# A mixture-of-experts FFN moved, one expert per turn, into the loop of a top-k attention, on one core

## The edit

The stage of the experts is gone. Each expert is cut into six pieces (two halves of W1, two of W2, two of the scatter) that run in slots 0, 1, 3, 4, 5 and 6 of one turn of the first attention, each through `ring[2]`, on PE between the shifted scores of chunk 1 and the fourth score tile. ACT copies the pieces out of PSUM with the bias; gelu is computed as a polynomial on POOL, Tanh on ACT, and two more operations on POOL. POOL builds the weighted one-hot matrices and adds the scattered result to `ffn_out`, which `finish(0)` adds with one identity matmul for each of two chunks. The second half of the value sums on PE is moved ahead of the shifted scores of chunk 2 in every slot. W1 and W2 are single-buffered and loaded in the attention's loop.

```diff
@@ -159,23 +161,27 @@
         rden = sb("rden", [P, 2, QT])
 
 
+        wout = sb("wout", [P, CCH * D])
...
-        hT = E_lo[:, CCH * D:CCH * D + 2 * FFC * CAP].rearrange("p (s f c) -> p s f c", s=2, f=FFC)
-        W1b = E_hi[:, 0:2 * FF].rearrange("p (s f) -> p s f", s=2)
-        W2b = E_hi[:, 2 * FF:4 * FF].rearrange("p (s c d) -> p s c d", s=2, c=FFC)
         iota_i = E_hi[:, 4 * FF:4 * FF + SRC].bitcast(I32)
+        W1b = yT[:, 0, :]
+        W2b = yT[:, 1, :].rearrange("p (c d) -> p c d", c=FFC)
+        pre, poly, bent = qf, qr[:, 0, :], qr[:, 1, :]
+        summed = qr
+        hT = wout[:, SRC:SRC + FFC * CAP].rearrange("p (f c) -> p f c", f=FFC)
+        ffn_out = wout[:, 0:SRC]
+        out_e = sb("out_e", [P, 2, D])
+        at_w = sb("at_w", [P, 2])
         wg = sb("wg", [P, CCH, EXPERTS])
         wcol = sb("wcol", [P, CCH])
...
+        MOE_STEPS = 6
+        MOE_SLOT = {0: 0, 1: 1, 3: 2, 4: 3, 5: 4, 6: 5}
...
+                            if l == 0 and k == 0 and b == 0:
+
+                                wait(sp, s_mo, g * MOE_STEPS - MOE_STEPS + 2)
+                                load_w1(g)
+                            if l == 0 and k == 1 and b == 1:
+
+                                wait(sp, s_mo, g * MOE_STEPS - MOE_STEPS + 4)
+                                load_w2(g)
+
+
+            def load_w1(e):
                 w1 = a["L0_ffn_W1"][e:e + 1] if isinstance(e, int) else a["L0_ffn_W1"][bass.ds(e, 1)]
+                sp.dma_start(W1b, w1.rearrange("e d f -> (e d) f")).then_inc(s_W1, 16)
+
+            def load_w2(e):
                 w2 = a["L0_ffn_W2"][e:e + 1] if isinstance(e, int) else a["L0_ffn_W2"][bass.ds(e, 1)]
-                sp.dma_start(W1b[:, slot, :], w1.rearrange("e d f -> (e d) f")).then_inc(s_We[slot], 16)
-                sp.dma_start(W2b[:, slot, :, :],
-                             w2.rearrange("e (c p) d -> p (e c) d", p=P)).then_inc(s_We[slot], 16)
-
-            sp.wait_ge(s_const, 1)
-            for e in range(2):
-                load_expert(e, e)
+                sp.dma_start(W2b, w2.rearrange("e (c p) d -> p (e c) d", p=P)).then_inc(s_W2, 16)
+
+            load_w1(0)
+            load_w2(0)
...
-            with sp.Fori(1, EXPERTS // 2) as g:
-                for s in range(2):
-
-                    wait(sp, s_oe, 4 * g + 2 * s - 2)
-                    load_expert(2 * g + s, s)
...
+            pool.memset(ffn_out, 0.0)
+            pool.drain()
+
+            def curve(g, f2):
+
+                wait(pool, s_moc, g * MOE_STEPS + f2 + 1)
+                if f2 == 1:
+                    wait(pool, s_bent, g * 2 + 1)
+                pool.tensor_tensor(poly, pre[:, f2, :], pre[:, f2, :], ALU.mult)
+                pool.drain()
+                pool.tensor_scalar(poly, poly, CUBIC, 1.0, ALU.mult, ALU.add)
+                pool.drain()
+                pool.tensor_tensor(poly, poly, pre[:, f2, :], ALU.mult).then_inc(s_poly, 1)
+
+            def gelu(g, f2):
+
+                wait(pool, s_bent, g * 2 + f2 + 1)
+                pool.tensor_scalar(bent, bent, 1.0, 0.5, ALU.add, ALU.mult)
+                pool.drain()
+                pool.tensor_tensor(hT[:, 2 * f2:2 * f2 + 2, :].rearrange("p f c -> p (f c)"), bent, pre[:, f2, :],
+                                   ALU.mult).then_inc(s_hT, 1)
+
+            def places(g, c):
+
+                col = slice(2 * g + c, 2 * g + c + 1) if isinstance(g, int) else bass.ds(g * 2 + c, 1)
+                e = slice(g, g + 1) if isinstance(g, int) else bass.ds(g, 1)
+                wait(pool, s_moc, g * MOE_STEPS + 1)
+                pool.tensor_copy(at_w[:, 0:1], idx[:, c, e])
+                pool.tensor_copy(at_w[:, 1:2], wcol[:, col])
+                pool.drain()
+                pool.tensor_scalar(hot[:, c, :], iota[:, :], at_w[:, 0:1], at_w[:, 1:2], ALU.is_equal, ALU.mult) \
+                    .then_inc(s_hot, 1)
+
+            def add_up(g, h):
+
+                wait(pool, s_moc, g * MOE_STEPS + h + 5)
+                half = ffn_out[:, h * CH:(h + 1) * CH]
+                pool.tensor_tensor(half, half, summed[:, h, :], ALU.add).then_inc(s_added, 1)
...
                         lagged(3, numerators, (s - 3) % SLOTS)
+                        if s == 3 and not last:
+                            gelu(g, 1)
                         lagged(2, unchosen, 4)
                         lagged(2, unchosen, 5)
                         lagged(3, divide, g, s, 3)
                         values()
+                        if s == 1 and not last:
+                            curve(g, 0)
+                        if s == 2 and not last:
+                            gelu(g, 0)
+                            curve(g, 1)
+                        if s in (3, 4) and not last:
+                            places(g, s - 3)
+                        if s in (6, 7) and not last:
+                            add_up(g, s - 6)
                         lagged(2, unchosen, 6)
                         lagged(2, unchosen, 7)
                         lagged(1, unchosen, 0)
...
-            with act.Fori(0, EXPERTS // 2) as g:
-                for s in range(2):
-                    for f in range(FFC):
-                        act.wait_ge(s_h, g * 8 + s * 4 + f + 1)
-                        src = bank[f][:, 0:CAP]
-                        act.activation(hT[:, s, f, :], src, ACT.Gelu_apprx_tanh,
-                                       bias=b1_sb[:, bass.ds(g * (2 * FFC) + (s * FFC + f), 1)]).then_inc(s_ha, 1)
...
+                def expert(g, m):
+
+                    wait(act, s_mo, g * MOE_STEPS + m + 1)
+                    src = ring[2]
+                    if m < 2:
+                        if not isinstance(g, int) or g >= 1:
+
+                            wait(act, s_hT, g * 2 + m - 1)
+                        for f in range(2):
+                            col = 2 * m + f
+                            col = slice(FFC * g + col, FFC * g + col + 1) if isinstance(g, int) \
+                                else bass.ds(g * FFC + col, 1)
+                            n = act.activation(pre[:, m, f * CAP:(f + 1) * CAP], src[:, f * CAP:(f + 1) * CAP],
+                                               ACT.Identity, bias=b1_sb[:, col])
+                        n.then_inc(s_moc, 1)
+                    elif m < 4:
+                        act.copy(out_e[:, m - 2, :], src[:, 0:D]).then_inc(s_moc, 1)
+                    else:
+                        act.copy(summed[:, m - 4, :], src[:, :]).then_inc(s_moc, 1)
+
+                def bend(g, f2):
+
+                    wait(act, s_poly, g * 2 + f2 + 1)
+                    if f2 == 1:
+                        wait(act, s_hT, g * 2 + 1)
+                    act.activation(bent, poly, ACT.Tanh, scale=BEND).then_inc(s_bent, 1)
...
                         lagged(1, masks, 1)
+                        if s in MOE_SLOT and not last:
+                            expert(g, MOE_SLOT[s])
                         lagged(1, exps, 0)
                         lagged(1, masks, 2)
                         lagged(1, exps, 1)
                         lagged(1, masks, 3)
+                        if s in (1, 2) and not last:
+                            bend(g, s - 1)
...
+            act.wait_ge(s_p2[0], 2 * NCH)
...
-                if l == 0:
-
-                    for j in range(CCH):
-                        if j >= 2:
-                            dve.wait_ge(s_hotu, j - 1)
-                        dve.tensor_scalar(hot[:, j % 2, :], iota[:, :], idxf[:, j % 2, j // 2:j // 2 + 1], None,
-                                          ALU.is_equal).then_inc(s_hot, 1)
...
-            dve.wait_ge(s_wcol, 1)
-            with dve.Fori(0, EXPERTS // 2) as g:
-                for s in range(2):
-                    for c in range(2):
-                        wait(dve, s_oe, g * 4 + s * 2 + c + 1)
-                        j = g * 4 + (s * 2 + c)
-                        dve.tensor_scalar(wout[:, bass.ds(g * (4 * D) + (2 * s + c) * D, D)], ring[c][:, 0:D],
-                                          wcol[:, bass.ds(j, 1)], None, ALU.mult).then_inc(s_ow, 1)
...
-            pe.wait_ge(s_gTc, NCH)
...
-            def expert(g, s, first):
...
+                def expert(g, m, i):
+
+                    if not isinstance(i, int) or i >= 1:
+
+                        wait(pe, s_rows[l], i)
+                    if m == 0:
+                        wait(pe, s_W1, g * 16 + 16)
+                    if m == 2:
+                        wait(pe, s_W2, g * 16 + 16)
+                        wait(pe, s_hT, g * 2 + 2)
+                    if m == 4:
+                        wait(pe, s_moc, g * MOE_STEPS + 4)
+                        wait(pe, s_hot, g * 2 + 2)
+                    if m < 2:
+                        cols = bass.ds(g * CAP, CAP) if not isinstance(g, int) else slice(g * CAP, (g + 1) * CAP)
+                        for f in range(2):
+                            n = pe.matmul(ring[2][:, f * CAP:(f + 1) * CAP],
```

(100 more changed lines are left out.)

## The program it belongs to

```python
def L0_attn(x):      # per head: scores, 16 largest of a row kept, the others set to 0, softmax, @ v
    vals, idx = top_k(q @ k.T / sqrt(8), 16)
    attn = softmax(zeros.at[rows, idx].set(vals))
    return (attn @ v) @ Wo + bo
def L0_ffn(xn):      # E=8 experts, C=256 tokens each, D=128, FF=512
    tok = top_idx.T
    h = gelu(einsum('ecd,edf->ecf', xn[tok], W1) + b1[:, None], approximate=True)
    out_e = einsum('ecf,efd->ecd', h, W2) + b2[:, None]
    return zeros_like(xn).at[tok].add(out_e * combine_weights[tok, e][..., None])
x = x + L0_attn(layernorm(x)) + L0_ffn(layernorm(x))
x = x + L1_attn(layernorm(x)) + L1_ffn(layernorm(x))
```

## Where the time went without the edit

| What | Value |
|---|---|
| Median of 3 runs | 1624.77 us (1613.84 to 1629.18) |
| Profiled execution, its own time | 1625.6 us |
| Its span | 1623.8 us |
| PE / DVE / ACT / POOL busy, share of span | 87% / 81% / 65% / 41% |
| PE / DVE / ACT / POOL busy in 200 to 1000 us | 697.9 / 784.7 / 567.3 / 466.4 of 800 us |
| PE / DVE / ACT / POOL busy in 80 to 110 us | 27.8 / 2.1 / 6.7 / 0.0 of 30 us |
| Granted TensorE clock in 80 to 110 us, and in 200 to 1000 us | 0.53, 0.97 of full speed |

### One profiled run, no edit

The page is one execution under the profiler, slowest core; times in us unless marked ns, Lnnn a source line. Parts: engine busy times, 40 slices in busy tenths (PEclk is TensorE's granted clock), DMA queues, the critical chain, the costliest instruction groups (busy, mean ns, idle before and its releaser), DMA issues.

```text
span 1623.8 us, 33593 instructions
## 1 busy us (share of the span) xinstructions
PE 1406.8 (87%) x9250; PEld 599.6 (37%) x9250; DVE 1309.5 (81%) x1646; ACT 1051.4 (65%) x2107; POOL 672.0 (41%) x2051
## 2 busy tenths in 40 slices
PE   4685888888888888888888888894899999999997
PEld 2561333333333333333333333342233343333333
DVE  7308999999999999999999999436876777667772
ACT  4222777667767767767767677713467777777775
POOL 6402555555555555555555556500221222111110
PEclk9566999999999999999999999997789999999999
DMA  4220000000000000000000000002000000000000
GB/s 134 78 62 19 9 16 9 16 9 12 11 8 15 8 16 8 14 9 8 16 8 15 9 8 1 1 0 82 33 19 23 20 20 21 22 22 22 22 7 27
DMA packets 26708, 34.84 MB, mean 21 GB/s; under 512 B 4161, under 2 KB 12513, under 8 KB 26594
## 3 DMA queue, kind: packets, MB, share of 16 engines
q1 hardware_dynamic: 25570, 32.61, 6.1%
q0 software_dynamic: 1024, 1.12, 0.3%
HBM read 25.86 MB, written 7.86 MB: 21 GB/s over the span
## 4 chain that ended last, share of the span: by engine, by line
PE 56%; issue 17%; DVE 10%; ACT 7%; POOLq 4%; POOL 4%; DVEq 0%; DMA 0%; ACTq 0%
PE pv L1078 12%; PE ring L1055 11%; PE S L1030 6%; DVE R L783 5%; PE S L1031 5%; PE pv L1087 5%; DVE top L777 3%; PE ring L1062 3%; ACT E L633 3%; PE ring L1065 3%; PE ring L1043 2%; PE ring L1196 2%; PE ring L1007 2%; PE pv L1098 1%; PE S L999 1%
## 5 line engine op out<-in xcount | busy, mean ns | idle before, releaser
L633 ACT ACTIVATE E<-ring 128x512 f32<-128x512 f32 x1024 | 579.3, 610 | 250.9 <-PE ring L1065 218.6
L1055 PE MATMUL ring<-Qop,Kop 99*128 99x512 bf16 x1024 | 379.5, 392 | 44.8 <-ACT E L633 25.6
L773 DVE TENSOR_REDUCE rowmax<-S 128x1 f32<-128x1024 f32 x256 | 310.9, 1217 | 131.7 <-PE S L1031 131.5
L495 POOL TENSOR_SCALAR u<-u 128x512 bf16<-128x512 bf16 x512 | 304.0, 614 | 91.8 <-PE ring L1065 83.7
L771 DVE MAX8 top<-S 128x8 f32<-128x1024 f32 x256 | 311.4, 1216 | 17.8 <-PE S L1031 9.8
L783 DVE MATCH_REPLACE8 R<-top,S 128x1024 f32<-128x1024 f32 x256 | 310.1, 1211 | 0.0
L777 DVE MAX8 top<-R 128x8 f32<-128x1024 f32 x256 | 308.8, 1206 | 0.0
L626 ACT ACTIVATE u<-ring 128x512 bf16<-128x512 f32 x512 | 306.5, 600 | 1.2 <-PE ring L1055 1.1
L1078 PE MATMUL pv<-E,Vst 128*32 128x512 f32 x2048 | 283.5, 627 | 0.8 <-ACT E L633 0.7
L1030 PE MATMUL S<-Kop,Qop 72*128 72x512 bf16 x512 | 202.4, 395 | 25.1 <-DVE R L783 15.5
L1055 PEld LDWEIGHTS ring<-Qop,Kop 99*128 99x128 bf16 x1024 | 101.2, 103 | 299.5 <-ACT E L633 152.0
(11 more groups left out here) (173 smaller groups left out, 1174.6 us busy)
## 6 DMA issues: line engine op xcount, KB each, us to landing
Qop<-q_d SPq DMA_DIRECT2D x64, 144.0 KB
Kop<-k_d SPq DMA_DIRECT2D x192, 48.0 KB
E<-in_L_ffn_W_dram SPq DMA_DIRECT2D x16, 256.0 KB, 2.8
q_d<-parts_q SPq DMA_DIRECT2D x12, 256.0 KB, 3.1
k_d<-parts_k SPq DMA_DIRECT2D x4, 768.0 KB, 5.0
out_dram<-x_sb SPq DMA_DIRECT2D x4, 256.0 KB, 2.7
xn_d<-xn SPq DMA_DIRECT2D x1, 512.0 KB, 3.3
wg<-ffn_combine_weights_dram,idx POOLq DMA_INDIRECT x16, 2.4
```

The lines of the kernel that those rows point to most:

```text
L495: pool.tensor_scalar(u[:, par, kc, :], u[:, par, kc, :], 1.0, 0.0, ALU.min, ALU.max).then_inc(s_ones[l], 1)
L633: act.activation(E[:, par, kc, :], ring[kc % 3][:, :], ACT.Exp).then_inc(s_E[l], 1)
L773: dve.tensor_reduce(rowmax[:, par, t:t + 1], S[t % 2][:, :], AX_X, ALU.max).then_inc(s_m2[l], 1)
L1055: pe.matmul(ring[kc % 3][:, :], Kop[k][b][0:KROWS, kc * P:(kc + 1) * P], Qop[k][b][0:KROWS, half * CH:(half + 1) * CH], start=True, stop=True,
```

## Forecast, written ahead of the run

VectorE was taken to set the pace inside the first attention, busy 784.7 of 800 us. The sum was 1624.8 - 90 (start and end) + 29 (PE) + 30 (POOL) = about 1594 us, range 1555 to 1640 us.

## Timing with the edit

The kernel now needs 1.2% more time.

The changed kernel takes 1645.18 us (median of 4 runs, 1640.96 to 1649.51) against 1625.26 us before: ratio 1.012, 95% interval 1.0063 to 1.0177. It is slower by about 20 us. The profiled execution took 1649.51 us, its span is 1647.3 us.

A forecast was written before the change was run, and what follows sets the result against it.

The forecast's parts named there:

- 0.8 us of slack: Fourth score tile, first attention: ready at 602.93 us, wanted by VectorE at 603.70 us; only PE work beyond this stalls VectorE.
- The saving at the start and the end: Before and after the first attention: earlier attention start and cheaper final matmuls together gain about 90 us.
- the experts' stage: Kernel start: first MAX8 at 126.2 us; without this stage the attention can start at about 60 us, 60 to 66 us gained.
- the one-hot matmuls: End of first attention: 32 matmuls taking 27.6 us replaced by two identity matmuls of 0.9 us, 26 us gained.
- No table loads in the loop: ScalarE in the first attention: Tanh and Exp ran behind each other without a table load, so no loads return.
- PE's term: Ahead of the fourth score tile: 8.4 us of pieces a turn, VectorE stalls 3.6 us a turn, 29 us in eight turns.
- POOL's term: Slots 1 to 3: 3 to 5 us each on POOL, costing 2 to 6 us a turn, 16 to 48 us, likeliest 30.
- the subtrahends: POOL in slots 1 to 3: its added operations delay the next subtrahends; counted within the 2 to 6 us a turn.
- POOL's work as a whole: Loop: ten operations of 512 columns and two of 1024, sized by the 0.6 us of POOL's bf16 operation.
- The two terms: Loop of the first attention: 29 us for PE's pieces and 30 us for POOL's delays, added to the forecast time.
- The way to the other side: Slots 1 to 3: float32 POOL operations take double, engines queue; 14 us a turn, 112 us, 1647 us; over 1% slower 0.16.

## Afterwards

### Why the prediction was wrong: the loop gave back twice what was put down for it

The main cause: the first attention's loop became 120 us longer (893.2 to 1013.1 us from first to last slot), while the start and the end saved only 95 us. (A turn is eight slots, a slot one pass over four score tiles; each turn carries one expert, cut into six pieces.) The loop grew because the experts' work, 19.8 us a turn on POOL and some 8.1 us a turn on PE, was put into a pipeline of engines in order, where 0.8 us of slack had been seen at a score tile. Each engine's share cost more than was put down: PE's 53 us alone for 29, POOL's 80 us alone for 30. With both POOL's operations and PE's products of the pieces cut to 8 columns, and all waits and ScalarE's copies kept, the kernel took 1536.8 us instead of 1645.2; with the pieces left out altogether it took 1539.5 us.

- **The saving at the start and the end was right.** Foretold were 60 to 66 us for the experts' stage and 26 us for the one-hot matmuls, about 90 us together; it was 95 us. The first MAX8 moved from 126.2 to 58.1 us (68 us), and the stretch from the attention's last slot to the second attention became 27.0 us shorter.
- **No table loads in the loop: right.** In the attention of the changed kernel (60 to 1090 us) ScalarE has no table load, though Tanh and Exp alternate. The Trainium skill, page "ScalarE: Activation LUTs", section "Table sets: the hidden batching unit", has tanh in the set of exp; the trace agrees. In the kernel before, the gelu function had three loads of 1283 ns each between 60 and 125 us.
- **PE's term was too small, though right where it was charged.** The forecast took 8.4 us of pieces a turn (in the changed kernel's trace about 8.1 us) and charged only what went beyond 0.8 us of slack at the fourth score tile: 3.6 us a turn, 29 us. With POOL's operations cut short VectorE waited 4.6 us a turn for the fourth tile, one us more than foretold. But the products cost 1590.3 - 1536.8 = 53 us. The step that failed is that nothing was put down for the other three tiles: VectorE waited 4.3 us a turn for them, and 1.6 us with the products small too. PE was near its limit over the whole slot, not late for one tile: with each piece moved behind the fourth tile the kernel took 1645.0 us, unchanged, and the waits moved to the next tiles (17.2 us a turn in all, 17.0 us before the move).
- **POOL's term was too small, and this is the larger miss.** The forecast had 3 to 5 us of POOL's time in each of slots 1 to 3 and priced their effect at 2 to 6 us a turn, likeliest 30 us in all. The times were near: the operations took 2.9, 4.8 and 5.7 us in these slots. What failed is the price of the wait. Cutting POOL's operations alone took away 55 us, and 80 us (1616.8 - 1536.8), 10 us a turn, when the products were small too. POOL's lateness reached PE in two ways. ScalarE waited 2.77 us for the polynomial, as the forecast said it would, but this kept the sums' copy from PE for 3.79 us and starved VectorE for 5.04 us. With Tanh moved a slot later that wait was gone, but the kernel only fell to 1629.1 us, since PE then waited 1.65 us for the masks that POOL clips behind the polynomial; the forecast had looked at the subtrahends there, not at these masks.
- **POOL's work as a whole was also sized too low.** It was 19.8 us a turn. Ten operations of 512 columns and two of 1024, at the 0.6 us that a bf16 operation of 512 columns took, make 8.4 us; the two additions were not counted (2.5 us). The one-hot matrix of 1024 columns with two per-partition operands took 3.80 us, and the operations of two tensors took 1.04 to 1.27 us. The Trainium skill, page "GPSIMD Engine Reference", section "4.1 Engine selection", puts two-input elementwise operations on GpSimd at about twice VectorE's time; here it is 1.27 us against 0.69 us on VectorE, so the trace agrees. The second one-hot matrix (3.8 us) and the additions ran in slots for which nothing had been put down.
- **The two terms do not add up.** PE's products cost 53 us with POOL's operations short, POOL's operations 80 us with the products small, 133 us together; but both at once cost 108 us: part of what each costs alone is hidden behind the other. The forecast added its two terms to 59 us. The sum of the terms is not what made it too low: both were too small.
- **The way to the other side was named** in the prediction, with its time: POOL's float32 operations at double the estimate, polynomial, Tanh and gelu queued across three engines, a turn longer by 14 us, 1647 us. The turn grew by 15.0 us and the time is 1645.2 us. That the number fits so well is partly luck: it puts the growth down to POOL's queue, but PE's products are part of it, and POOL's float32 operations with immediates took 0.62 us, no more than the estimate. It was also given too little weight: one chance in six for slower, and a range that ended at 1640 us.

What stays open: how much of the loss is the TensorE clock. It was granted at 0.92 of full speed between 200 and 900 us where it was 0.97 before, and stood at half from about 611 to 622 us, around PE's gap of 3.79 us. Behind that gap the matmuls up to the next score tile took 3.86 us (613.64 to 617.50); the same ones had taken 2.37 us a slot earlier at nearly full clock (595.50 to 597.87), so by this estimate some 1.5 of VectorE's 5.04 us are the clock's. No run separated the clock from the gaps that come before it. With PE's products small the mean clock was as low (0.91) and the kernel still 28 us faster; with POOL's operations short it was 0.96, with both 0.98. So the low clock came with POOL's lateness, and what it costs is inside the 80 us. Also not settled is the slot boundary of 17.5 us in the kernel without pieces, and how the 80 us divide between the polynomial and the one-hot matrices, which were not cut apart. With small products VectorE waited 7.6 us a turn in the two slots behind the polynomials and 3.5 us in the two behind the one-hot matrices (the first of them also behind the second gelu), which points to the polynomials, Tanh and gelu as the larger part.

### What to carry to other kernels

Idle shares of 13% on PE and 42% on POOL are not room: in a software pipeline of engines in order, ask for each inserted operation what stands behind it in its engine's order, and who waits for that in the same slot. A whole slot between the links of a cross-engine chain such as polynomial, Tanh, gelu helps (16 us here), but is not enough while long operations stand ahead of something that another engine needs soon; these should be short. Judge each insertion at every point where the next engine waits, not only at the one that it stands in front of. Size an operation on POOL from a row of the same type and operand kinds, as 0.6 us for a bf16 operation with immediates said nothing of 3.8 us for one with two per-partition operands.

### What the runs showed of the hardware

- On POOL, TENSOR_SCALAR of 128x512 float32 with immediates took 0.62 us, as long as the bf16 one (0.61 us); TENSOR_TENSOR with two different inputs took 1.27 us and with the same tile twice 1.04 us. TENSOR_SCALAR (is_equal, mult) of 128x1024 with two per-partition operands took 3.80 us; VectorE's is_equal with one such operand had taken 0.75 us. At 8 columns the POOL form took 0.41 us and the immediate form 0.20 us.
- VectorE's operations were hardly slower beside a busier POOL: MAX8 of the score tiles took 1216 ns before and 1226 ns after, the mean of 256, while POOL's busy time rose from 672.0 to 830.0 us; with the pieces left out it was 1233 ns between 200 and 900 us, with POOL less busy, so the traces show no slowing by POOL.
- PE's gaps of 3.79 us (to 613.64 us) and 2.62 us (to 692.93 us) were followed by a granted clock of 0.50, the lower of its two levels (1.2 GHz), which was back at 1.00 (2.4 GHz) at about 622 and 701 us. The matmuls at half pace behind the first gap are those that VectorE waits for.
